# Two attention and mixture-of-experts layers on one core: tokens in tiles of 128 in the dense part, and its rows stored as the first value of the experts' sum

## The edit

The router, the routing and the down products go by G = 7 tiles of 128 tokens, where they went by 8 batches of 100; the last tile begins at token 672, so its first 96 rows are tokens that the sixth also has, and these are left out of the choice, of the table and of the store. After them, the shared expert's rows are written to the first sum in DRAM, and combine no longer reads acc. In the second layer the normalized rows come back from DRAM by these tiles. In the first layer ScalarE takes the down products out of PSUM (VectorE did), and VectorE takes over two weight splits and two products from GpSimd. At the start x comes by batches inside the first layer norm's block, where it came whole in a block of its own.

```diff
+G = -(-T // P)
+FIRST_OF = tuple(min(t * P, T - P) for t in range(G))
+OLD_ROWS = (G - 1) * P - FIRST_OF[-1]
...
@@ layer_norm, with inputs in the first layer's attention
                 for t in range(B):
+                    if inputs:
+                        dve.wait_ge(x_in[t], 16)
                     dve.bn_stats(stats[:, t, :], x[:, t, :]).then_inc(stats_done, 1)
...
+                    sp.dma_start(env.gate[:, 0:2], g_attention.broadcast_to([P, 2])).then_inc(gate_in, 16)
+                    sp.dma_start(env.gate[:, 2:4], g_ffn.broadcast_to([P, 2])).then_inc(gate_in, 16)
+                    for t in range(B):
+                        sp.dma_start(x[:, t, :], x_rows[t]).then_inc(x_in[t], 16)
...
@@ dense_and_route
-        BY_POOL = ROUTE_AT + 6
+        BY_POOL = ROUTE_AT + 4
+        LOWS_BY_POOL = BY_POOL // 2 + 1 if swiglu else FC
...
-                sp.wait_ge(scattered, B * K * 16)
-                sp.dma_start(table[:, :, :], env.slot_table[0:slots, :].rearrange("(r n) a -> r n a", n=P))\
-                    .then_inc(table_in, 16)
+                if not swiglu:
+                    sp.wait_ge(env.rows_out, 16 * B)
+                    for t in range(G):
+                        sp.dma_start(acc[:, t, :], env.xn_rows[FIRST_OF[t]:FIRST_OF[t] + P, :]).then_inc(rows_back, 16)
+                def begin_sum(t):
+                    sp.wait_ge(down_out, (NDH - 1) * G + t + 1)
+                    new = OLD_ROWS if t == G - 1 else 0
+                    sp.dma_start(env.moe_sum[0][t * P:t * P + P - new, :], acc[new:P, t, :]).then_inc(sum_begun, 16)
...
+                for t in range(G):
+                    begin_sum(t)
+                if swiglu:
+                    sp.wait_ge(table_zero, 16)
+                    sp.wait_ge(scattered, G * K * 16)
+                    sp.dma_start(table[:, :, :], env.slot_table[0:slots, :].rearrange("(r n) a -> r n a", n=P))\
+                        .then_inc(table_in, 16)
+                sp.wait_ge(sum_begun, 16 * G)
...
-                    if half == 1 and f + 2 < FC:
+                    if half == 1 and f + 2 < LOWS_BY_POOL:
                         split_low(f + 2)
...
-                for t in range(B):
+                for t in range(G):
                     for k in range(K):
                         pool.indirect_dma_start(
...
-                    for t in range(B):
-                        n = hf * B + t
+                    for t in range(G):
+                        n = hf * G + t
                         if n >= 2:
                             pe.wait_ge(down_out, n - 1)
                         for f in range(8):
-                            last = pe.matmul(pg[n % 2][0:S, :], hT[:, hf * 8 + f, t * S:(t + 1) * S], wd[hf][:, f, :],
+                            last = pe.matmul(pg[n % 2][:, :], hT[:, hf * 8 + f, FIRST_OF[t]:FIRST_OF[t] + P], wd[hf][:, f, :],
...
+                if swiglu:
+                    act.wait_ge(sig_ready, 1)
+                    act.wait_ge(env.rows_out, 16 * B)
+                    for t in range(G):
+                        act.wait_ge(down_mm, t + 1)
+                        act.activation(acc[:, t, :], pg[t % 2][:, :], ACT.Copy, scale=sig[:, t:t + 1])\
+                            .then_inc(down_out, 1)
...
-                for t in range(B):
+                for t in range(G):
                     link(dve.max(top[:, t, :], logit[:, t, :]))
                     link(dve.max_index(top_i[:, t, :], top[:, t, :], logit[:, t, :]))
...
-                dve.wait_ge(env.rows_out, 16 * B)
                 if swiglu:
                     for n in range(BY_POOL, NP_):
                         f, half = n // 2, n % 2
+                        if half == 0 and f + 1 < FC:
+                            late = f + 1
+                            dve.wait_ge(w_high, late + 1)
+                            dve.tensor_tensor(ws[late % 2][1][:, :, :, :],
+                                              wu_by_chunk[:, :, :, late * P:(late + 1) * P],
+                                              ws[late % 2][0][:, :, :, :].bitcast(F32), ALU.subtract)\
+                                .then_inc(w_low_late, 1)
                         dve.wait_ge(up_out, n + 1)
...
                 else:
-                    for t in range(B):
+                    dve.wait_ge(rows_back, 16 * G)
+                    for t in range(G):
                         dve.tensor_tensor(acc[:, t, :], acc[:, t, :], rowb[:, :], ALU.add).then_inc(acc_step, 1)
...
@@ combine
                 for t in range(B):
-                    dve.scalar_tensor_tensor(out=x[:, t, :], in0=env.acc[:, t, :], scalar=gate, in1=x[:, t, :],
-                                             op0=ALU.mult, op1=ALU.add).then_inc(acc_done, 1)
-                for t in range(B):
                     dve.wait_ge(sums_in[t], 16 * len(moe))
-                    dve.wait_ge(acc_done, t + 1)
...
@@ program
-                sp.dma_start(env.x[:, :, :], a["x"].rearrange("b s d -> s b d")).then_inc(start_in, 16)
...
+        env.inputs = (a["x"], a["g_xattn"], a["g_ffn"])
```

More of the change, by code:

```diff
@@ L50, with layer_norm @@
     pass
-def layer_norm(nc, env, with_rows, loads):
+def layer_norm(nc, env, with_rows, loads, inputs=None):
     with ExitStack() as cx:
@@ L73, in layer_norm @@
         xn_done, turned, copied, env.rows_out = sem("xn_done"), sem("turned"), sem("copied"), sem("rows_out")
+        if inputs:
+            x_in, gate_in = [sem(f"x_in{t}") for t in range(B)], sem("gate_in")
+            ident_step, gate_done = sem("ident_step"), sem("gate_done")
         with nc.Block() as block:
@@ L89, in _ @@
                                       ALU.subtract, ALU.mult).then_inc(xn_done, 1)
+            if inputs:
+                @block.gpsimd
+                def _(pool):
+                    pool.memset(ident[:, :], 0.0).then_inc(ident_step, 1)
+                    pool.wait_ge(ident_step, 1)
+                    pool.affine_select(out=ident[:, :], in_=ident[:, :], compare_op=ALU.not_equal, fill=1.0,
+                                       base=0, pattern=[[-1, P]], channel_multiplier=1).then_inc(ident_step, 1)
             @block.scalar
             def _(act):
+                if inputs:
+                    act.wait_ge(gate_in, 32)
+                    act.activation(env.gate[:, :], env.gate[:, :], ACT.Tanh).then_inc(gate_done, 1)
                 act.wait_ge(var_done, B + 1)
@@ L100, in _ @@
             def _(pe):
+                if inputs:
+                    pe.wait_ge(ident_step, 2)
                 for t in range(B):
@@ L110, in _ @@
             def _(sp):
+                if inputs:
+                    x_rows, g_attention, g_ffn = inputs
+                    sp.dma_start(env.gate[:, 0:2], g_attention.broadcast_to([P, 2])).then_inc(gate_in, 16)
+                    sp.dma_start(env.gate[:, 2:4], g_ffn.broadcast_to([P, 2])).then_inc(gate_in, 16)
+                    for t in range(B):
+                        sp.dma_start(x[:, t, :], x_rows[t]).then_inc(x_in[t], 16)
                 for dst, src, arrived in loads:
@@ L151, in attention @@
                 (wq[:, :, :], w_q, wq_in), (bq[:, :], b_q, wq_in), (wk_raw[:, :, :], w_k, kv_in[0]),
-                (wv_raw[:, :, :], w_v, kv_in[1]), (first_raw[:, :, :], env.ctxT[0], first_in)))
+                (wv_raw[:, :, :], w_v, kv_in[1]), (first_raw[:, :, :], env.ctxT[0], first_in)),
+                env.inputs if layer == 0 else None)
             pq = [cq.enter_context(nc.psum_tensor(env.name(f"pq{n}"), [P, TH], F32)) for n in range(2)]
@@ L748, in pb @@
             return cx.enter_context(nc.psum_tensor(env.name(n), s, F32))
-        x, xnT, acc = env.x, env.xnT, env.acc
+        xnT, acc = env.xnT, env.acc_tiles
         UPW = 2 * IS0 if swiglu else I1
@@ L759, in dense_and_route @@
         if not swiglu:
[L760 to L766, removed]
-        unused_i, unused = sb("unused_i", [P, P], I32), sb("unused", [P, P, 2])
@@ L768, in dense_and_route @@
[L768 to L777, removed]
+            rowb, gb = sb("rowb", [P, D]), sb("gb", [P, E])
@@ new lines, in dense_and_route @@
+        ones, before = sb("ones", [P, P]), sb("before", [P, P])
+        ones_r, before_r = sb("ones_r", [P, P], F32R), sb("before_r", [P, P], F32R)
+        iota_i, iota_e = sb("iota_i", [P, E], I32), sb("iota_e", [P, E])
+        behind_i, behind = sb("behind_i", [P, G, K], I32), sb("behind", [P, G, K])
+        token_i = sb("token_i", [P, G], I32)
+        entry = sb("entry", [P, G, K, 2])
+        unused_i, unused = sb("unused_i", [P, P], I32), sb("unused", [P, P, 2])
+        logit, z = sb("logit", [P, G, E]), sb("z", [P, G])
@@ L778, in dense_and_route @@
+        red, rsum = sb("red", [P, G]), sb("rsum", [P, G])
+        sig = sb("sig", [P, G])
+        top, top_i = sb("top", [P, G, 8]), sb("top_i", [P, G, 8], U32)
+        top_f = sb("top_f", [P, G, K])
+        eq = sb("eq", [P, G, K, E])
+        chosen, pos = sb("chosen", [P, G, E]), sb("pos", [P, G, E])
```

(129 more changed lines are left out.)

22 lines of the change are left out of this document (11 added, 11 removed).

## The program it belongs to

```python
x = x + tanh(g_xattn[0]) * attention0(layernorm(x), ctx)
x = x + tanh(g_ffn[0]) * ffn0(layernorm(x))
x = x + tanh(g_xattn[1]) * attention1(layernorm(x), ctx)
x = x + tanh(g_ffn[1]) * ffn1(layernorm(x))

def ffn0(x):                       # 64 experts, 8 a token, at most 256 tokens each
    shared = (silu(gu[:, :1024]) * gu[:, 1024:] @ down) * sigmoid(x @ shared_gate)   # gu = x @ gate_up
    w, idx = top_k(softmax(x @ gate_w), 8); w = w / w.sum()
    pos = rank of the token among those of its expert
    return shared + sum_k w[k] * expert[idx[k]](x) * (pos < 256)

def ffn1(x):                       # 8 experts, 2 a token
    w, idx = top_k(softmax(x @ gate_w + gate_b), 2); w = w / (w.sum() + 1e-9)
    return x + gelu(x @ w1 + b1) @ w2 + b2 + sum_k w[k] * expert[idx[k]](x)
```

## Where the time went without the edit

| what | value |
|---|---|
| time, median of 3 runs | 2371.56 us (2364.83 to 2374.55) |
| the profiled execution's own time | 2365.47 us |
| its span in the trace | 2363.7 us |
| granted TensorE clock, mean | 0.948 of full |
| PE busy | 2142.5 us (91%) |
| PE weight loads (PEld) busy | 1513.5 us (64%) |
| VectorE (DVE) busy | 1292.4 us (55%) |
| ScalarE (ACT) busy | 1013.9 us (43%) |
| GpSimd (POOL) busy | 566.0 us (24%) |
| layer norm and dense_and_route, first layer | 550 to 736 us of the span |
| layer norm and dense_and_route, second layer | to 1935 us, down products from 1823 us |

### Its profile

The page is one execution under the profiler, slowest core; times in us unless marked ns, Lnnn a source line. Parts: engine busy times, 40 slices in busy tenths (PEclk is TensorE's granted clock), DMA queues, the critical chain, the costliest instruction groups (busy, mean ns, idle before and its releaser), DMA issues. The chain is left out here.

```text
span 2363.7 us, 39798 instructions
## 1 busy us (share of the span) xinstructions
PE 2142.5 (91%) x13422; PEld 1513.5 (64%) x13423; DVE 1292.4 (55%) x2824; ACT 1013.9 (43%) x2355; POOL 566.0 (24%) x556
## 2 busy tenths in 40 slices
PE   5899999988993999999669999999889979999995
PEld 3777777767941444444337777777678327777773
DVE  4577777766641222222266777777541117777776
ACT  2466666663200111111125666666533005665663
POOL 3100000002474555555330000000024002233221
PEclk9999999996996999999879999999769989999998
DMA  7100000003004999998540000000031026756552
GB/s 261 39 32 32 32 32 31 7 1 140 1 1 181 337 317 346 345 344 261 125 163 26 27 27 27 27 27 1 2 139 36 1 92 252 258 214 238 203 182 69
DMA packets 64820, 287.94 MB, mean 122 GB/s; under 512 B 11740, under 2 KB 12142, under 8 KB 45354
## 3 DMA queue, kind: packets, MB, share of 16 engines
q1 hardware_dynamic: 42842, 246.40, 27.6%
q0 software_dynamic: 21840, 39.69, 7.8%
HBM read 257.85 MB, written 33.96 MB: 123 GB/s over the span
## 5 line engine op out<-in xcount | busy, mean ns | idle before, releaser
L664 ACT ACTIVATE probs<-ps,less_max 100x362 f32<-100x362 f32 (+1 forms) x512 | 282.3, 563 | 163.3 <-DVE less_max L539 88.6
L1300 PE MATMUL pgu<-ring,xT 128*128 x560 | 266.3, 598 | 3.6 <-DVE xT L1368 2.0
L650 ACT ACTIVATE pTs<-pt 128x300 f32<-128x300 f32 x512 | 189.4, 425 | 124.7 <-PE pt L441 123.5
L441 PE MATMUL pt<-ident,probs 100*128 100x100 f32 (+1 forms) x1536 | 185.3, 259 | 33.6 <-ACT pTs L650 31.6
L441 PEld LDWEIGHTS pt<-ident,probs 100*128 100x128 f32 (+1 forms) x1536 | 157.4, 142 | 71.3 <-issue 44.4
L573 DVE TENSOR_SCALAR probs<-probs,factor 100x362 f32<-100x362 f32 (+1 forms) x512 | 178.0, 411 | 1.7
L1300 PEld LDWEIGHTS pgu<-ring,xT 128*128 128x128 f32 x560 | 100.7, 192 | 108.3 <-issue 108.1
L1657 DVE TENSOR_TENSOR ws_low<-w,ws_high 128x2048 fp32r<-128x2048 f32 x63 | 142.8, 2290 | 24.2 <-ACT ws_high L1588 24.2
L1346 ACT ACTIVATE sg<-pgu 128x256 f32<-128x256 f32 x70 | 26.8, 383 | 296.4 <-PE pgu L1300 296.4
L539 DVE CUSTOM_DVE_ANT_0 ps<-ps,madd 100x362 f32<-100x362 f32 (+1 forms) x256 | 128.7, 564 | 23.7 <-PE ps L427 23.5
L1314 PE MATMUL pd<-ring,hT 128*128 x280 | 132.0, 594 | 0.9 <-ACT y L1342 0.7
(11 more groups left out here) (261 smaller groups left out, 5012.1 us busy)
## 6 DMA issues: line engine op xcount, KB each, us to landing
ring<-in_l_ew SPq DMA_DIRECT2D x64, 1536.0 KB, 7.6
w<-in_l_ew SPq DMA_DIRECT2D x64, 1024.0 KB, 7.9
xnT<-in_ctxT SPq DMA_DIRECT2D x14, 1444.0 KB, 6.7
wu<-in_l_up SPq DMA_DIRECT2D x2, 4096.0 KB, 12.6
b<-in_l_eb SPq DMA_DIRECT2D x8, 1024.0 KB, 4.6
moe_sum<-zrow SPq DMA_DIRECT2D x3, 2048.0 KB, 15.3
moe<-moe_sum SPq DMA_DIRECT2D x24, 200.0 KB
wd<-in_l_down SPq DMA_DIRECT2D x2, 2048.0 KB
```

The costliest lines, as they stand in the source:

```text
L441: last = pe.transpose(pt[0:n, half, (kc % 3) * S:(kc % 3 + 1) * S], probs[g % 2 * HPC + j][:, kc * P:kc * P + n], ident[0:S, 0:S])
L650: act.activation(pTs[:, g % 2, j, 3 * half:3 * half + 3, :].rearrange("k c q -> k (c q)"), pt[:, half, 0:3 * S], ACT.Copy).then_inc(t_out, 1)
L664: act.activation(probs[g % 2 * HPC + j][:, k0:k1], ps[j][0:S, 0:k1 - k0], ACT.Exp, bias=less_max[:, g, seg, j:j + 1], scale=-1.0 if masked ...
L1300: last = pe.matmul(pgu[p][:, :], xT[p][:, c, :], wgu[c], start=c == 0, stop=c == DC - 1)
```

## Forecast, written ahead of the run

GpSimd's scatters were to bound the first dense stage's end, PE the second's. The terms 24 + 13.7 + 1 - 3 + 5 + 3 = 44 us came off 2371.6, giving 2327 us, range 2314 to 2341.

## On the chip

Faster: a run takes 1.6% less time than it did.

The changed kernel took 2332.55 us (median of 4 runs, 2323.18 to 2336.46), the kernel before 2371.02 us (median of 4, three of them those of the table before). The ratio is 0.9837, with a 95% interval of 0.9806 to 0.9868: 38.5 us, 1.6%, faster.

A forecast was written before the change was run, and what follows sets the result against it.

The forecast's parts named there:

- Start of the scatters: First dense stage: GpSimd stops after the product starting at 630.50, so scatters start near 630 instead of 644.11.
- PE freed some 3 us earlier by the shorter choice: First dense stage: choosing experts in seven rounds, not eight, frees PE some 3 us earlier.
- 56 scatters for 64: First dense stage: 56 scatters at 1.35 us each last 76 us and end near 706.
- Scatters and down products finish together: First dense stage: scatters end near 706, down products near 703; table read near 707, experts start about 24 us earlier.
- Second dense stage: Second layer, bound by PE: two of sixteen 6.87 us down-product pieces go, 13.7 us, plus router gain, less write cost.
- Shorter router product: Second layer's dense stage: the shorter router product gives about 1 us.
- Write of the last rows: Second layer: writing the sum's last rows, waited for before the experts begin, costs about 3 us.
- Start, forecast 5 us: Kernel start: statistics, 4.84 us after the whole load of x, overlap the load batch by batch, saving 5 us.
- Final sum: Last combine: VectorE loses eight multiply-adds, partly hidden by loads, saving 3 us.
- The way to a slower kernel: Rows read back stall PE in layer two, sum's writes delay layer one's table: about 2385 us; slower by over 0.5%, 0.02.
- the first sum: First layer's combine: put at nothing, no gain counted.

The follow-up runs named there:

- the four kernels made from it: Changed kernel with splits and products back on GpSimd, 2340.63 us; eight more scatters, 2341.89; an eighth down-product tile, 2333.81; second layer's rows read early, 2321.79.
- the kernel before with the hand-over: Kernel before, with VectorE taking the last two weight splits and two more first-layer products from GpSimd: 2353.06 us against 2369.09, ratio 0.9937.

## Review

### Why the prediction was right

The main cause is the first layer's dense stage, from the issue of the router's weights to that of the first expert weights. It went from 186.5 to 158.5 us: 27.9 us of the 33.0 by which the spans of the two traces differ (38.5 by the medians). It ended with GpSimd's indirect DMAs (the scatters) into the slot table, about 1.35 us each and one after the other; the table was read at 731.28, while the last down product had been out since 712.57. The change made them start 17.1 us earlier and left out eight of 64.

- **Start of the scatters, forecast at about 630: right in kind, too late.** 630 lies 80.3 us into the stage of the trace before; they began at 624.58, 77.4 us into that of the trace after. They waited for the slots, and the forecast left these at 629.88, though the choice of experts that it shortened by 3 us comes ahead of them: they came 3.9 us earlier in the stage. Giving the two weight splits and two products back to GpSimd put 10.2 us back on the stage (168.7 us). Handing them to VectorE in the kernel before took 12.2 us off it (174.2 us), of which 1.7 go with a shorter wait of PE in that trace, and 16 us off the time (interval 10 to 20).
- **PE freed some 3 us earlier by the shorter choice: right for the choice, but the clock behind it was left out.** PE's first product on the chosen experts came 57.1 us into the stage before and 53.4 after, 3.7 us earlier; its first down product came 107.7 and 100.7 us into it, 7.0 us earlier. With the work given back to GpSimd the first scatter too was still 7.0 us earlier than before the change. The trace before shows PE standing 5.14 us for the choice of experts, and then a granted clock of 0.93 over 50 us (part of them at 1.2 GHz), where the changed kernel has no such wait and a clock of 1.00: 7% of 50 us are some 3.5 us, an estimate. That these make up the 7 us is argued from the traces; no run takes the wait away alone. The wait also varies: in the kernel before with only the splits and products handed to VectorE, and so with the same code for the choice, it was 2.38 us, and the first down product came at 106.0. The changed kernel and the four kernels made from it had no such wait in any trace, and their first down products came at 100.4 to 101.5. Timeline of PE before and after, then windows of before and of after (length; busy time of PE, PEld, VectorE, ScalarE and GpSimd; granted clock, DMA share, GB/s):

```profile
606.73 0.27 PE L913 MATMUL ppos<-chosen_r,before_r 100*100 100x64 f32 x1 [5.14 <-DVE chosen_r L1040]
```

```profile
600.55 0.19 PE L968 MATMUL ppos<-chosen_r,before_r 128*128 128x64 f32 x1
```

```profile
607.00:657.00 50.00, 48.67 (x257) 48.08 (x256) 20.85 (x40) 11.84 (x23) 23.78 (x19) 0.93 0.01 1
```

```profile
597.00:648.00 51.00, 49.34 (x277) 49.02 (x276) 28.64 (x49) 13.98 (x27) 29.49 (x26) 1.00 0.01 1
```

- **56 scatters for 64: right.** Eight more in the changed kernel cost 9.6 us; between first scatter and table read the trace after has 10.9 us less than the one before.
- **Scatters and down products finish together, the experts start 24 us earlier: right in kind, 27.9 us.** The last down product came out 13.9 us earlier in the stage, 7.0 from PE's earlier start and 6.87 from the tile that went, where some 10 were forecast. The last row store was issued 3.9 us before the table's read, and with an eighth tile of 6.87 us on PE the stage took 4.0 us more.
- **Second dense stage, forecast 13.7 + 1 - 3 = 11.7 us: it gave 5.6.** The 13.7 us of two tiles of 6.87 came. The step that failed is that the rows read back were priced only as the way to a slower kernel and had no term in the sum: they came behind the second half of the down weights, VectorE added the biases late, and PE waited 4.05 us and restarted at a lower clock (0.77 over 7.1 us). With the rows read early the stage took 199.6 us, 10.9 less than before. The wait was between 1.3 and 4.05 us in four runs with the late read, and the stage between 200.5 and 204.8 us.
- **Shorter router product, forecast 1 us: the wrong sign.** It went from 10.90 to 12.18 us in the first layer and from 10.81 to 12.09 in the second. The moving side does not set this time: 65 moving columns in the first layer and 8 in the second took the same. 56 weight loads of 128 columns took longer than 64 of 100: one came every 217 ns against 170, a ratio of 1.28, that of the columns, at a granted clock of 0.50 in both. The Trainium skill, page "TensorE: Matmul & The Clock Gate", section "LDWEIGHTS (loading the stationary operand)", has a load's time in proportion to its columns; the trace agrees. The page's formula, columns / 1.2 in ns, would give 107 ns for 128 columns, and 217 were measured. Timeline of PE in the two layers, before and then after:

```profile
563.64 10.90 PE L902 MATMUL pl<-wg,xnT 128*100 128x65 f32 x64 [0.85 <-PEq L74]
1738.99 10.81 PE L902 MATMUL pl<-wg,xnT 128*100 128x8 f32 x64 [0.85 <-PEq L74]
```

```profile
561.17 12.18 PE L957 MATMUL pl<-wg,xnT 128*128 128x65 f32 x56 [0.85 <-PEq L83]
1711.10 12.09 PE L957 MATMUL pl<-wg,xnT 128*128 128x8 f32 x56 [0.85 <-PEq L83]
```

- **Write of the last rows, forecast 3 us: 1.6 us.** From the last down eviction to the experts' first load it took 2.73 us, before 1.13. With two tiles' 13.7 us, less 1.3 for the router and 1.6 here, the stage should gain 10.8 us; it gained 10.9 when the rows came early.
- **Start, forecast 5 us: 4.6.** VectorE's statistics overlap the load of x and end at 14.40, before at 19.09.
- **Final sum, forecast 3 us: 0.6.** VectorE's eight multiply-adds took 5.39 us, and they went, but what they left is a wait for the loads of the sum: 3.1 us from the first load's issue (2314.39 after, 2346.81 before), and two shorter ones. VectorE in the last combine, timeline before and then after:

```profile
2346.86 5.39 DVE L1728 SCALAR_TENSOR_TENSOR x<-acc,gate,x 100x512 f32<-100x512 f32 x8 [8.78 <-PEq L1449]
2352.16 5.54 DVE L1736 SCALAR_TENSOR_TENSOR x<-moe,gate,x 100x512 f32<-100x512 f32 x8
```

```profile
2317.53 4.10 DVE L1802 SCALAR_TENSOR_TENSOR x<-moe,gate,x 100x512 f32<-100x512 f32 x5 [11.61 <-DMA moe<-moe_sum]
2321.96 0.75 DVE L1802 SCALAR_TENSOR_TENSOR x<-moe,gate,x 100x512 f32<-100x512 f32 x1 [0.32 <-DMA moe<-moe_sum]
2323.20 1.48 DVE L1802 SCALAR_TENSOR_TENSOR x<-moe,gate,x 100x512 f32<-100x512 f32 x2 [0.49 <-DMA moe<-moe_sum]
```

- **The way to a slower kernel, 2385 us: half of it came, at a smaller price.** The rows read back did keep PE waiting, but the sum's writes did not hold up the table, whose read came 3.9 us behind the last of them. No sum stood behind the 2385.

So 44 us were forecast and 38.5 measured. The first dense stage gave 4 us more, the second 6 less, the final sum 2 less, and the first sum, put at nothing, gave 1.1: 39.8 us in all, the errors of the terms in part cancelling. In the traces, attention and experts took 6.8 us of it back; the trace before was 5.5 us under its kernel's median. The mechanism of the main term was right; that the total came so near owes something to errors of both signs.

### What to carry to other kernels

When one engine issues a row of small transfers that a whole stage waits for, its start is worth as much as its length: move that engine's other work away first, then count the transfers. When data that used to stay on chip is read back, look where its load stands in the queue and what it comes behind; an early place in the queue cost nothing that the trace shows and saved 1 to 5 us. Fewer tiles pay where the width of a tile does not set its time (a tile's half of the down products took 6.87 us with 100 tokens and 6.86 with 128); where weight loads set it, as in the router's product, seven tiles of 128 columns cost 12% more than eight of 100. And when a step is shortened, everything that follows from it moves too: the slots as well as PE.

### What the runs showed of the hardware

An indirect DMA of 128 rows held GpSimd for 0.96 us, most of those with 100 rows for 0.99: the number of rows did not matter, the number of DMAs did, at 0.30 us more from most of them to the next.

Seven reads of 256 KB that were issued right behind one of 2048 KB took a median of 12.3 us to land, longer than the 9.7 us of the large one. DMA issues of the changed kernel in that stretch: tile, KB each, median us to landing.

```profile
wu<-in_l_down SPq DMA_DIRECT2D x1, 2048.0 KB, 9.7
acc<-xn_rows SPq DMA_DIRECT2D x7, 256.0 KB, 12.3
```

The first experts' stage, the same code in all kernels, took 439.8 us in the trace of before and between 443.8 and 450.9 in the six others, the kernel before with the hand-over among them (447.5). Whether an earlier start makes it longer, or the one trace of before was short, stays open.
